# MLP weights loaded raw into their own slots and folded there by VectorE and ScalarE; a second operand buffer for the projections

**Profiler page.** The page is one execution under the profiler, slowest core; times in us unless marked ns, Lnnn a source line. Parts: engine busy times, 40 slices in busy tenths (PEclk is TensorE's granted clock), DMA queues, the critical chain, the costliest instruction groups (busy, mean ns, idle before and its releaser), DMA issues. The chain is left out here.

```text
span 1046.9 us, 13700 instructions
## 1 busy us (share of the span) xinstructions
PE 950.7 (91%) x4320; PEld 707.4 (68%) x4320; DVE 699.0 (67%) x989; ACT 391.9 (37%) x650; POOL 448.1 (43%) x387
## 2 busy tenths in 40 slices
PE   4899499999981799999999999799998999999995
PEld 4788388888861588888888887577456555555553
DVE  6899877888989511221331248996767788688685
ACT  3521322323211122422343244334444554545545
POOL 4588000002888886071044007742883243333442
PEclk9999799999996799999999999999999999999998
DMA  6214202121242521111022023223020301202002
GB/s 245 81 61 155 75 31 100 60 100 60 80 154 86 180 86 55 41 41 41 1 81 80 0 94 107 60 71 131 8 73 2 121 1 41 80 0 80 1 1 80
DMA packets 26153, 74.56 MB, mean 71 GB/s; under 512 B 2816, under 2 KB 2944, under 8 KB 24960
## 3 DMA queue, kind: packets, MB, share of 16 engines
q1 hardware_dynamic: 21504, 57.26, 15.1%
q0 software_dynamic: 4608, 16.78, 4.8%
HBM read 53.06 MB, written 20.97 MB: 71 GB/s over the span
## 5 line engine op out<-in xcount | busy, mean ns | idle before, releaser
L1405 PE MATMUL ps<-rhs,arena 128*128 128x512 f32 x576 | 228.3, 396 | 43.2 <-ACT wrk L772 23.5
L1406 PE MATMUL ps<-rhs,arena 128*128 128x512 f32 x576 | 226.8, 394 | 0.0
L1407 PE MATMUL ps<-rhs,arena 128*128 128x512 f32 x576 | 226.7, 394 | 0.0
L1288 DVE SCALAR_TENSOR_TENSOR praw<-ps,gus,praw 128x512 f32<-128x512 f32 x264 | 182.9, 744 | 58.2 <-PE ps L1562 54.4
L1261 DVE TENSOR_TENSOR hid<-act_h,hid 128x512 fp32r<-128x512 f32 x64 | 53.2, 831 | 214.0 <-ACT hid L827 213.9
L1405 PEld LDWEIGHTS ps<-rhs,arena 128*128 128x128 f32 x576 | 109.8, 191 | 69.5 <-issue 23.8
L1561 PE MATMUL ps<-x,gu 128*128 128x512 f16 x352 | 135.3, 384 | 3.7 <-DVE x L1255 2.5
L1405 PE MATMUL ps<-arena 128*128 128x512 f32 (+1 forms) x224 | 114.9, 513 | 20.4 <-DVE arena L1016 14.1
L1562 PE MATMUL ps<-x,gu 128*128 128x512 f16 x352 | 133.4, 379 | 0.0
L557 POOL TENSOR_TENSOR arena<-praw 128x256 f32 (+1 forms) x64 | 56.1, 877 | 162.3 <-PE ps L1407 151.2
L1407 PEld LDWEIGHTS ps<-rhs,arena 128*128 128x128 f32 x576 | 109.6, 190 | 23.5
(11 more groups left out here) (168 smaller groups left out, 1648.9 us busy)
## 6 DMA issues: line engine op xcount, KB each, us to landing
praw<-w_d POOLq DMA_DIRECT2D x32, 512.0 KB, 3.6
ev<-wT_d SPq DMA_DIRECT2D x4, 1024.0 KB, 6.1
stage<-xT_d SPq DMA_DIRECT2D x4, 1024.0 KB, 4.8
spill_t<-wrk SPq DMA_DIRECT2D x8, 512.0 KB, 3.1
spill_g<-ev SPq DMA_DIRECT2D x8, 512.0 KB, 3.6
spill_u<-wrk SPq DMA_DIRECT2D x8, 512.0 KB, 2.6
stage<-spill_t SPq DMA_DIRECT2D x4, 1024.0 KB, 5.0
stage<-spill_u SPq DMA_DIRECT2D x8, 512.0 KB, 3.5
```

Source lines behind the costliest of these rows:

```text
L1288: stt(acc(j, i), ps[:, bank[first][name, j, g]], gus[:, 2 * j + i, g:g + 1], acc(j, i), ALU.mult, ALU.add).then_inc(dve_c, VC.step(f"{name ...
L1405: nc.tensor.matmul(o, w_h, x_h, start=first, stop=False)
L1406: nc.tensor.matmul(o, w_h, x_l, start=False, stop=False)
L1407: return nc.tensor.matmul(o, w_l, x_h, start=False, stop=last)
```

**Starting point.**

| what | value |
|---|---|
| median of 3 runs | 1048.34 us (1046.8 to 1051.41) |
| profiled execution: its own time, its span | 1048.87 us, 1046.9 us |
| TensorE matmuls, busy | 950.7 us (91%) |
| VectorE, ScalarE, GpSimd busy | 699.0, 391.9, 448.1 us |
| mean granted TensorE clock | 0.971 of full |
| L755, ScalarE copy of 128x512 out of PSUM, mean | 600 ns |
| L823, ScalarE relu of 128x512, mean | 689 ns |
| L557, GpSimd 128x256 of a weight's fold, x64 | 56.1 us |

**Task.**

```python
x_hat = fft(x)                                    # x: 2048 x 512
q, k, v = x @ Wq, fft(x @ Wk), fft(x @ Wv)
attn = cumsum(conj(fft(q)) * k * v, axis=-2)
x_hat = x_hat + attn
s, target = fft(x @ Ws), fft(x @ Wt)
t_args = conj(s) * x_hat
h = relu(concat(t_args.real, t_args.imag) @ W1 + b1) @ W2 + b2      # W1: 1024 x 2048, W2: 2048 x 1024
x_hat = x_hat + target * complex(h[..., :512], h[..., 512:]) - s * t_args
x = layernorm(x + real(ifft(x_hat)))
x = layernorm(x + ffn(x))       # gated FFN, FP4 weights, inner width 1408, RMS norm of its output
```

**Change tried.** GpSimd only issues the loads of the 32 weights: own and mirror go raw into the slot that the weight will have, 8 of them at the start of stage A and each of the other 24 when the last tile of stage A has used that slot. VectorE adds and subtracts in place (two 128x256 operations, into the mirror half), ScalarE copies the result to the high half, VectorE subtracts for the low half (128x512). The 8 early weights are folded two per tile in stage A, the 24 others two per hidden block in the MLP's tile 0. Tiles of stage A take turns between `rhs` and `rhs_odd`; the next operand's high part is written after results 15 to 18 and its low part after `c2i1`. The loops of ScalarE and VectorE over the tiles of stage A are unrolled, that of TensorE by two.

```diff
+EARLY = N_BW - NM
+PER_TILE = EARLY // NT
+NLD = 8
...
+RHI_AFTER = {15: 0, 16: 1, 17: 2, 18: 3}
+FOLD_AT = {("c2i", 0): 0, ("c2i", 1): 1}
+HI_AFTER = {9: 0, 21: 1}
+REST_AT = {("s_ir", 0): 0, ("s_ir", 1): 1}
...
-        for n in range(12 * p, 12 * p + 11):
+        for n in range(12 * p, 12 * p + 12):
             act.append(f"ev{n}")
-        if p == 1:
-            act += [f"rhi{k}" for k in range(KT)]
-        act += [f"ev{12 * p + 11}", f"sq_r{p}", f"sq_i{p}"]
+            if n in RHI_AFTER:
+                act.append(f"rhi{RHI_AFTER[n]}")
+        act += [f"sq_r{p}", f"sq_i{p}"]
...
+        with ExitStack() as over_arena:
+            raw_of_slots = [over_arena.enter_context(nc.sbuf_tensor(f"raw_w{i}", [P, EARLY, 2, 512], F32))
+                            for i in range(N_BW // EARLY)]
...
+        with nc.sbuf_tensor("rhs_odd", [P, 2, KT, TT], F32R) as rhs_odd:
+            pass
+        praw = sb("praw", [P, 2, 2, 512])
...
+        def raw_w(n):
+
+            return raw_of_slots[b_slot(n) // EARLY][:, b_slot(n) % EARLY]
+
+        def operand_of(t):
+
+            return rhs_odd if t % 2 else rhs
...
-            def load_b(n, b):
-                pool.dma_start(praw[:, b].rearrange("q h n -> q (h n)"),
-                               w12[bass.ds(n, 1)].rearrange("a q n -> (a q) n")).then_inc(ld_p[b], 16)
-
-            def fold_b(i, b, slot, n_before):
-
-
-                own, mirror = quad(praw[:, b, 0]), quad(praw[:, b, 1])
-                n = i * 2 + b
-                hi, lo = slot
-
-                def passed():
-                    pool.sem_inc(folds_seen, 1)
-
-                def together(to):
-                    nc.gpsimd.tensor_tensor(quad(to)[:, :, 0], own[:, :, 0], mirror[:, :, 0], ALU.add)
-                    return nc.gpsimd.tensor_tensor(quad(to)[:, :, 1], own[:, :, 1], mirror[:, :, 1], ALU.subtract)
-
-                if n_before is not None:
-                    pool.wait_ge(pe_a, n_before(n))
-                pool.wait_ge(ld_p[b], i * 16 + 16)
-                passed()
-                together(hi).then_inc(fold, 1)
-                pool.wait_ge(fold, n + 1)
-                passed()
-                nc.gpsimd.tensor_tensor(praw[:, b, 0], praw[:, b, 0], hi.bitcast(F32), ALU.subtract).then_inc(prep_rest, 1)
-                pool.wait_ge(prep_rest, n + 1)
-                passed()
-                together(lo).then_inc(prep_b, 1)
-                pool.wait_ge(prep_b, n + 1)
-
-            def slot_at(s):
-                v = arena[:, bass.ds(s, 1)]
-                return v[:, 0, 0], v[:, 0, 1]
+            def load_raw(n):
+                i = n % NLD
+                if n >= NLD:
+                    pool.wait_ge(ld_raw[i], 16 * (n // NLD))
+                pool.dma_start(raw_w(n).rearrange("q h n -> q (h n)"), w12[n]).then_inc(ld_raw[i], 16)
 
             pool.sem_inc(pool_b, 2 * GB.size)
             pool.sem_inc(pool_c, GC.size)
-            pool.wait_ge(i_lo, 1)
-            for b in range(2):
-                load_b(b, b)
             pool.wait_ge(wf_mm, KT * len(WEIGHTS))
-            early = N_BW - NM
-            with pool.Fori(0, early // 2) as i:
-                for b in range(2):
-                    fold_b(i, b, slot_at(i * 2 + (NM + b)), None)
-                    load_b(i * 2 + (2 + b), b)
-
-            def free_a(n):
-                return n + ((NT - 1) * NM + NM + 1 - early)
-
-            with pool.Fori(early // 2, N_BW // 2 - 1) as i:
-                for b in range(2):
-                    fold_b(i, b, slot_at(i * 2 + (b - early)), free_a)
-                    load_b(i * 2 + (2 + b), b)
-            i = N_BW // 2 - 1
-            for b in range(2):
-                fold_b(i, b, slot_at(i * 2 + (b - early)), free_a)
+            for n in range(EARLY):
+                load_raw(n)
+            for n in range(EARLY, N_BW):
+                pool.wait_ge(pe_a, PA.at(NT - 1, f"m{n - EARLY}"))
+                load_raw(n)
...
+            def rhi(t, k):
+                if k == 0:
+                    act.wait_ge(ld_stage, t * 16 + 32)
+                    if t:
+                        act.wait_ge(pe_a, PA.at(t - 1, f"m{NM - 1}"))
+                    else:
+                        act.wait_ge(i_lo, 1)
+                nc.scalar.activation(operand_of(t + 1)[:, 0, k], stage[:, k], ACT.Copy).then_inc(act_a, AA.step(f"rhi{k}"))
+
+            def fold_high(n):
+                act.wait_ge(fold, 2 * n + 2)
+                slot = b_slot(n)
+                nc.scalar.activation(arena[:, slot, 0], raw_w(n)[:, 1], ACT.Copy).then_inc(fold_hi, 1)
+
             def projections(t):
                 for p in range(2):
-                    for n in range(12 * p, 12 * p + 11):
+                    for n in range(12 * p, 12 * p + 12):
                         evacuate(t, n)
-                    if p == 1:
-                        act.wait_ge(ld_stage, t * 16 + 32)
-                        for k in range(KT):
-                            if k < KT - 1:
-                                act.wait_ge(rhs_used, t * (KT - 1) + k + 1)
-                            else:
-                                act.wait_ge(pe_a, PA.at(t, f"m{NM - 1}"))
-                            nc.scalar.activation(rhs[:, 0, k], stage[:, k], ACT.Copy).then_inc(act_a, AA.step(f"rhi{k}"))
-                    evacuate(t, 12 * p + 11)
+                        if n in RHI_AFTER:
+                            rhi(t, RHI_AFTER[n])
+                        if n in HI_AFTER:
+                            fold_high(t * PER_TILE + HI_AFTER[n])
                     act.wait_ge(dve_a, VA.at(t, "tfix0" if p == 0 else "t_i1"))
                     nc.scalar.activation(wrk[:, 5], evs(S_, p, 0), ACT.Square).then_inc(act_a, AA.step(f"sq_r{p}"))
                     nc.scalar.activation(wrk[:, 1], evs(S_, p, 1), ACT.Square).then_inc(act_a, AA.step(f"sq_i{p}"))
 
-            with act.Fori(0, NT) as t:
+            for t in range(NT):
...
-            mlp(0, False, next_operand)
+            def fold_beside(j):
+                for n in range(EARLY + 2 * j - 2, EARLY + 2 * j):
+                    if EARLY <= n < N_BW:
+                        fold_high(n)
+
+            mlp(0, False, next_operand, fold_beside)
...
+            def fold_sum(n):
+                own, mirror = quad(raw_w(n)[:, 0]), quad(raw_w(n)[:, 1])
+                dve.wait_ge(ld_raw[n % NLD], 16 * (n // NLD + 1))
+                tt(mirror[:, :, 0], own[:, :, 0], mirror[:, :, 0], ALU.add).then_inc(fold, 1)
+                tt(mirror[:, :, 1], own[:, :, 1], mirror[:, :, 1], ALU.subtract).then_inc(fold, 1)
+
+            def fold_rest(n):
+                slot = b_slot(n)
+                dve.wait_ge(fold_hi, n + 1)
+                tt(arena[:, slot, 1], raw_w(n)[:, 1], arena[:, slot, 0].bitcast(F32), ALU.subtract).then_inc(prep_b, 1)
...
+                def weights_at(name):
+                    if (name, p) in FOLD_AT:
+                        fold_sum(t * PER_TILE + FOLD_AT[name, p])
+                    if (name, p) in REST_AT:
+                        fold_rest(t * PER_TILE + REST_AT[name, p])
...
+                weights_at("c2i")
+                if p == 1:
+                    x = operand_of(t + 1)
+                    for k in range(KT):
+                        dve.wait_ge(act_a, AA.at(t, f"rhi{k}"))
+                        tt(x[:, 1, k], stage[:, k], x[:, 0, k].bitcast(F32), ALU.subtract
+                           ).then_inc(dve_a, VA.step(f"rlo{k}"))
...
+                weights_at("s_ir")
...
-                if p == 1:
-                    for k in range(KT):
-                        dve.wait_ge(act_a, AA.at(t, f"rhi{k}"))
-                        tt(rhs[:, 1, k], stage[:, k], rhs[:, 0, k].bitcast(F32), ALU.subtract
-                           ).then_inc(dve_a, VA.step(f"rlo{k}"))
...
-            with dve.Fori(0, NT - 1) as t:
+            for t in range(NT - 1):
...
+            def fold_beside(j):
+                for n in range(EARLY + 2 * j - 2, EARLY + 2 * j):
+                    if EARLY <= n < N_BW:
+                        fold_rest(n)
+                for n in range(EARLY + 2 * j, EARLY + 2 * j + 2):
+                    if n < N_BW:
+                        fold_sum(n)
+
+            mlp(0, fold_beside, next_operand)
             with dve.Fori(1, NT - 1) as t:
...
-            with pe.Fori(0, NT) as t:
+            def projections(t, rhs_t):
...
-                        x = operand(k) if parts == KT else (xs[:, 0, k], xs[:, 1, k])
+                        x = operand(k, rhs_t) if parts == KT else (xs[:, 0, k], xs[:, 1, k])
                         mm = product(ps[:, n % NBANK], weights(n, k), x, k == 0, k == parts - 1)
-                        if n == NM - 1 and k < KT - 1:
-                            mm.then_inc(rhs_used, 1)
...
+            with pe.Fori(0, NT // 2) as pair_of:
+                for i in range(2):
+                    projections(pair_of * 2 + i, operand_of(i))
```

(24 more changed lines are left out.)

**Outcome.** Run time went down by 4.8%.

| what | before | after |
|---|---|---|
| median | 1047.67 us (4 runs) | 996.86 us (996.32 to 999.3, 4 runs) |
| ratio after to before | | 0.9519, 95% interval 0.9505 to 0.9533 |
| span of the profiled execution | 1046.9 us | 995.5 us |
| TensorE matmuls, busy | 950.7 us | 943.1 us |
| VectorE, ScalarE, GpSimd busy | 699.0, 391.9, 448.1 us | 673.5, 411.3, 285.5 us |

What follows compares the result with a forecast made beforehand. The prediction took TensorE to bound stages A and B wherever nothing stops it, with 59 us lost to waits and clock below full. It summed 1048 - 59 + 7 = 996 us, with a range of 985 to 1013.

Steps and rivals of the forecast that it cites:

- What bounds the kernel: Stages A and B: TensorE bounds them wherever nothing stops it; 59 us lost in the stretches 90 to 170 and 250 to 415 us.
- VectorE beside GpSimd: Ahead of the MLP: both engines slow each other, a product taking 1.75 us instead of 0.69, behind the 23.5 us wait.
- The second buffer with the earlier writes takes the operand off the chain: Stage A, after tile 0: the 12.1 us wait for the operand's low part, written after VectorE's long chain, should go.
- Folds in the projections cost nothing: Stage A: folding adds 3 us per tile on VectorE, busy 65 of 80 us before, at no cost.
- 4 us given back in the MLP's first tile, 3 us at its start: MLP's tile 0: 4 us lost to the serial VectorE and ScalarE loop per hidden block; 3 us for entry into the MLP.

**Why the prediction was right.**

The main cause of the measured gain is that GpSimd no longer folds the MLP weights beside VectorE in stage A (projections and spectral products) and at the MLP's start. With the kernel before left whole but for the width of GpSimd's 160 fold operations, cut to 4 or 8 columns so that the fold itself is left out, the time was 991.6 us against 1048.2 us. VectorE was the engine that TensorE waited for, and GpSimd made it late.

**What bounds the kernel: right.** The prediction took 59 us as lost in 325 us of projections and early MLP, from TensorE's matmuls per us in an undisturbed stretch (4.41). After the change the same 325 us hold 1408 matmuls where they held 1175, a gain of 52.8 us. At 4.41 per us, 1433 would be no loss at all, so 5.7 us are left. The spans differ by 51.4 us, the rest being a start that is 1.5 us later.

**VectorE beside GpSimd: right, and the cause of both waits.** The prediction set one product of 0.69 us against 1.75 us beside the folds. It blamed this for the second wait of TensorE alone, 23.5 us ahead of the MLP; the runs show that it made the first one too, 12.1 us after tile 0. After the change the product takes 0.69 us in the last tile too, while the DMA engines moved 261 GB/s between 250 and 300 us (95 GB/s between 254 and 300 us before); so the transfers weren't what slowed it. With the folds put back on GpSimd in another form the time was 1069.3 us with two operand buffers and 1072.9 us with one. VectorE's operations with two inputs, 0.69 us with GpSimd at rest, took up to 2.2 us beside its folds in the kernel before and up to 2.5 us in these two, in turns with its operations. The Trainium skill ("SBUF — State Buffer", "Who interferes with whom") says that a VectorE instruction with two inputs in SBUF contends with a GpSimd instruction that reads SBUF. The same page of the Trainium skill ("SBUF: two separate sides") says that whichever of the two starts first keeps the shared port pair for its whole length. The traces agree with both.

**"The second buffer with the earlier writes takes the operand off the chain": wrong as a part of the gain.** The prediction laid the 12.1 us wait after tile 0 on the late write of the operand's low part. With one buffer and the writes at their old places, but the folds off GpSimd, the kernel took 995.9 us, against 996.9 us for the whole change. The old order costs next to nothing when VectorE is on time (waits of 0.4 us at the ends of tiles, and no time in all). The 12.1 us wait fell when GpSimd was already at rest, which hid its cause: VectorE had fallen 11 us behind before, with one product of tile 0 starting at 92.8 us where it starts at 81.8 us with GpSimd's work cut to a few columns. The profile before had the evidence: from 170 to 250 us, GpSimd at rest and the old order in force, TensorE was busy all 80 us across the end of a tile. Where VectorE is late, with the folds on GpSimd, the buffer gives 3.6 us (1072.9 to 1069.3).

**Folds in the projections cost nothing: right up to the last tile.** TensorE loses nothing from 90 to 250 us. From 170 to 250 us VectorE was busy 69.1 of 80 us, 4.1 more than before; the forecast was 3 us per tile, and a tile takes about 60 us; a fold's half-width operation takes 0.42 us and its full one 0.68 us.

**4 us given back in the MLP's first tile, 3 us at its start: the sum nearly right, the split not.** The prediction gave back 7 us in all; 5.7 us are left by the count of matmuls above. The fold's loop over VectorE and ScalarE, for which it set 4 us, costs nothing: it just fits into TensorE's own step of 5.4 us per hidden block, with low parts 5.4 to 5.5 us apart, relus that waited at most 0.2 us for TensorE in four of twelve blocks, and no wait of TensorE. The start, for which it set 3 us, costs all of it: TensorE waits 4.9 us for VectorE, and its first 12 matmuls then take 4.2 us, at a granted clock of 0.71 from 304 to 308 us. In the kernel with GpSimd's work cut to a few columns that wait was 1.2 us, the clock stayed at full, and the first 12 matmuls took 2.8 us. VectorE comes to the last tile's end later in the changed kernel: it folds as well, and it stood 2.6 and 2.8 us waiting for its own stores while the raw loads ran. The second of these waits was 0.6 us in the kernel with few columns. The 3.7 us by which TensorE waits longer, the 1.3 us that the first matmuls take longer and a 1.3 us later start of the projections make up 6.3 of the 6.4 us between the spans of the two kernels (995.5 and 989.1 us). How much of the 3.7 us is the stores and how much the folds wasn't tried.

**What to carry to other kernels.**

Elementwise work put on GpSimd because it is idle isn't free: when VectorE is the engine that others wait for, look whether the same VectorE operation takes longer in the stretches where GpSimd is busy, and count the work's cost there. The cost can show late: the wait of 12.1 us after tile 0 came when GpSimd was at rest again. The folds on GpSimd made a 0.69 us product take up to 2.2 us, while on VectorE and ScalarE they took about 1.5 and 0.6 us per weight, nearly all of it in idle time. Before giving a buffer to a wait, look for a place where the same order runs without the wait: if there is one, the wait has another cause.

**What the runs showed of the hardware.**

- VectorE and GpSimd took turns by whole operations. With the folds back on GpSimd and one operand buffer, VectorE's operations ended 0.54 to 0.57 us after an end of a GpSimd operation. Between two GpSimd operations without a semaphore wait between them VectorE rarely got through there (3 of 24 places), in the kernel before more often (12 of 27). It holds the other way too: a GpSimd operation of 0.72 us took 2.45 us beside two VectorE scans and ended 0.54 us after them.
- GpSimd's same amount of work can cost VectorE very differently: a fold of five operations per weight let 75 VectorE operations through in 86 us, one of four operations, on equally many columns and with shorter pauses, let 53. Which of the differences does it wasn't tried.
- It isn't only operations with two inputs: with the folds back on GpSimd and one operand buffer, VectorE's subtraction of one 128x512 block from a constant took 0.43 us in the six executions with GpSimd's folds at rest, and 1.38 and 1.76 us in the two beside them.
- GpSimd's operations of 4 or 8 columns, 160 of them, did not hold VectorE up measurably (0.68 us per product), though GpSimd showed as busy half of the stretch from 250 to 335 us. Part of that busy time seems to be its own waiting: the 128x4 subtraction took 0.20 us at its shortest and 2.47 us at its longest. GpSimd's busy share alone doesn't tell the cost.
- The same 128x512 operation with two inputs takes 0.69 us on VectorE and 1.30 us on GpSimd (L654, mean of 44, after the change). The Trainium skill ("GPSIMD Engine Reference", "Engine selection") gives about twice as slow for two inputs, and the trace agrees.
- At the MLP's start TensorE's clock went with its idle time: the grant was 0.71 in the 4 us from 304 us on, just after the 4.9 us wait, and stayed at full after a wait of 1.2 us. Idle time alone doesn't explain every fall: from 44 to 52 us, ahead of the projections, the grant was 0.86 and 0.71 in the changed kernel (0.50, the lower of the two levels, from 47 to 50 us) and 1.00 before, though TensorE had the same waits there in both, 0.6 and 1.2 us. The cause is open; it goes with the 1.5 us later start of the projections.
